# Five loops over groups of edges written out, in a four-layer graph network

**Profiler page.** One profiled execution on the slowest core, in us unless ns is written; L12 is line 12 of the kernel. 1 busy time (PEld: TensorE's weight loads), 2 busy tenths in 40 slices (PEclk: granted clock), 3 DMA queues, 4 the chain that ended last, 5 costly groups with the idle time before them and its releaser, 6 DMA issues. The chain is left out here.

```text
span 9675.1 us, 192193 instructions
## 1 busy us (share of the span) xinstructions
PE 7379.3 (76%) x41668; PEld 6269.9 (65%) x41668; DVE 6534.4 (68%) x25462; ACT 3532.0 (37%) x10585; POOL 6196.3 (64%) x7538
## 2 busy tenths in 40 slices
PE   0305787777888888999989997788777777777776
PEld 0204677767777776777767776677666666666665
DVE  4405777777788886555566665566777777777773
ACT  0002233232333332555556664688322222222222
POOL 6877888888876662777647773344566666666650
PEclk9999888888889996999989997555677777777775
DMA  5332222222221121222212221111222222222220
GB/s 199 79 61 46 45 45 45 45 45 45 45 41 34 35 34 23 53 54 54 49 43 59 59 59 27 48 48 48 47 43 41 43 42 43 42 42 43 42 36 9
DMA packets 684781, 468.52 MB, mean 48 GB/s; under 512 B 312707, under 2 KB 641592, under 8 KB 684003
## 3 DMA queue, kind: packets, MB, share of 16 engines
q0 software_dynamic: 256000, 249.17, 14.5%
q1 hardware_dynamic: 418178, 188.98, 8.2%
q10 hardware_dynamic: 10078, 25.68, 0.7%
HBM read 364.19 MB, written 97.24 MB: 48 GB/s over the span
## 5 line engine op out<-in xcount | busy, mean ns | idle before, releaser
L1315 POOL DMA_INDIRECT l_edges_message<-target_table,l_edges_rows x880 | 1422.3, 1616 | 207.5 <-issue 202.2
L839 PE MATMUL l_edges_sums<-l_edges_prod,l_edges_hot 128*125 128x192 f32 (+1 forms) x7040 | 1173.3, 320 | 8.2 <-issue 7.7
L1304 POOL DMA_INDIRECT l_edges_message<-message_table,l_edges_rows x880 | 900.9, 1024 | 399.6 <-issue 366.9
L1585 ACT ACTIVATE l_edges_logits_turned<-l_edges_head_logits 12x256 bf16<-12x256 f32 (+1 forms) x440 | 163.9, 373 | 2604.8 <-PE l_edges_head_logits L1434 2604.8
L839 PEld LDWEIGHTS l_edges_sums<-l_edges_prod,l_edges_hot 128*125 128x125 f32 x7040 | 1088.4, 188 | 10.3 <-issue 10.3
L1394 PE MATMUL l_edges_turned<-k_consts,l_edges_tensor_product 128*128 128x128 f32 x5280 | 797.1, 301 | 376.7 <-DVE l_edges_tensor_product L1688 190.0
L749 POOL DMA_INDIRECT l_edges_message<-message_table,l_edges_rows x880 | 871.6, 990 | 257.3 <-issue 209.5
L1328 POOL TENSOR_SCALAR l_edges_hot<-k_consts,l_edges_rows 128x125 f32<-128x125 f32 x880 | 613.3, 704 | 658.8 <-issue 652.2
L1420 PE MATMUL l_edges_dense<-l_edges_dense_v,l_edges_tensor_turned 128*128 128x128 f32 x5280 | 976.0, 335 | 0.0
L1394 PEld LDWEIGHTS l_edges_turned<-k_consts,l_edges_tensor_product 128*128 128x128 f32 x5280 | 668.1, 155 | 448.7 <-issue 447.0
L1420 PEld LDWEIGHTS l_edges_dense<-l_edges_dense_v,l_edges_tensor_turned 128*128 128x128 f32 x5280 | 908.7, 246 | 72.3 <-issue 61.7
(11 more groups left out here) (370 smaller groups left out, 18141.6 us busy)
## 6 DMA issues: line engine op xcount, KB each, us to landing
l_edges_rows<-rows_by_dst SPq DMA_DIRECT2D x660, 90.0 KB
l_edges_message<-message_table,l_edges_rows POOLq DMA_INDIRECT x1760
rows_by_dst<-front_pad_d SPq DMA_DIRECT2D x20, 990.0 KB, 17.3
l_radial_rows<-rows_by_dst SPq DMA_DIRECT2D x220, 90.0 KB
place_row_buffer<-in_edge_rows_dram SPq DMA_DIRECT2D x50, 328.1 KB
rows_by_src<-front_pad_s ACTq DMA_DIRECT2D x20, 759.0 KB
l_edges_rows<-rows_by_src SPq DMA_DIRECT2D x220, 69.0 KB
l_edges_message<-target_table,l_edges_rows POOLq DMA_INDIRECT x880, 3.5
```

Source lines behind the costliest of these rows:

```text
L839: last = pe.matmul(out[0:PB, bank, col:col + n], hot[b][:, u, y, :], m, start=u == 0, stop=u == 1, skip_group_check=True)
L1304: pool.indirect_dma_start(out=msg[s][:, u, :], out_offset=None, in_=k.table, in_offset=bass.IndirectOffsetOnAxis(ap=rows[s][:, u, R_SRC:R_ ...
L1315: pool.indirect_dma_start(out=msg[s][:, u, :], out_offset=None, in_=k.table_dst, in_offset=bass.IndirectOffsetOnAxis(ap=rows[s][:, u, R_DS ...
```

**Starting point.**

| | us |
|---|---|
| median of 3 runs (lowest, highest) | 9690.01 (9680.76, 9693.28) |
| the profiled execution | 9676.98 |
| its span | 9675.1 |

**Reference program.**

```python
h = jnp.maximum(_layernorm(x, axis=-1), 0.0)
x = x + _L0_gnn_ref(h, ...)          # attention, 4 heads
...                                  # layers 1 and 2 in the same way:
    w = silu(edge_scalars @ fc_w1 * _inv(R)) @ fc_w2 * _inv(FC_HID)
    es, ev = h_s[edge_src], h_v[edge_src]
    ...                              # products of w, es, ev and edge_attr
    agg_s = jax.ops.segment_sum(mid_s, edge_dst, num_segments=n) * inv_nn
x = x + _L3_gnn_ref(h, ...)          # attention, 8 heads
    h = silu(_ln(h @ rw2 + rb2, rg2, rbe2)); w = h @ rw3 + roff     # radial network
    amax = segment_max(a, edge_dst); a = jnp.exp(a - amax[edge_dst])
    ns = segment_sum(vs * a[..., None], edge_dst)
```

**Change tried.**

`steps` no longer uses `Fori`: the bodies are written out for all 220 groups and the groups that drain the pipeline. The group number g is then always a Python integer: every wait is on a constant, addresses of the DMAs are constants, and the conditions on the first groups (`past`, `group`, `later`) are decided while the program is built. The increments of `gate`, `sp_gate`, `pe_gate` and `dve_gate`, which nothing waits for and which stood between the waits and the first instruction of a stage, are gone, with their semaphores. The order of the stages on each engine, the buffers and the values waited for are as before.

```diff
     g = ring * j + (c - lag)
-    if isinstance(g, int) and not 0 <= g < count:
+    if not 0 <= g < count:
         return None
     return g, (c - lag) % ring, j + (c - lag) // ring
 def past(g, n):
-    return g >= n if isinstance(g, int) else True
+    return g >= n
 def steps(eng, body, lag, ring=RING, count=NG, part=None, until=0):
-    first = -(-(lag + ring) // ring)
-    for j in range(first):
-        for c in range(ring):
-            body(j, c)
-            if part:
-                part(j, c)
-    if part:
-        with eng.Fori(first, until) as j:
-            for c in range(ring):
-                body(j, c)
-                part(j, c)
-        first = until
-    with eng.Fori(first, count // ring) as j:
-        for c in range(ring):
-            body(j, c)
-    for i in range(count - count % ring, count + lag):
+    for i in range(count + lag):
         body(i // ring, i % ring)
+        if part and i // ring < until:
+            part(i // ring, i % ring)
...
 (late_edges, GpSimd and TensorE; the same in radial_hidden and attention_edges)
                     pool.wait_ge(row_in[s], r * 16 + 16)
                     if past(g, RING):
                         pool.wait_ge(multiplied, (g - RING) * 5 + 5)
-                    pool.sem_inc(gate, 1)
                     for u in range(2):
                         pool.indirect_dma_start(
...
                     pe.wait_ge(copied, g + 1)
-                    pe.sem_inc(gate, 1)
                     pe.matmul(p1[s % 2][0:64, 1, :], fc1, feat[s % 2][:], start=True, stop=True)\
...
 (attention_edges, VectorE)
                     if n % 2 == 0:
                         dve.wait_ge(spread, g * PAIRS + n // 2 + 1)
-                        dve.sem_inc(dve_gate, 1)
...
 def later(g, n):
-    return min(g + n, NG) if isinstance(g, int) else g + n
+    return min(g + n, NG)
```

More of the change, by code:

```diff
@@ L433, in __init__ @@
         self.evacs, self.products, self.outs = evacs, products, outs
-        self.staged, self.turned, self.copied, self.multiplied, self.stored, self.gate = (
-            k.sem(n) for n in ("staged", "turned", "copied", "multiplied", "stored", "gate"))
+        self.staged, self.turned, self.copied, self.multiplied, self.stored = (
+            k.sem(n) for n in ("staged", "turned", "copied", "multiplied", "stored"))
         self.stage = [k.sb(f"stage{c}", [PB, width]) for c in range(2)]
@@ L468, in body @@
                     pe.wait_ge(self.copied, evacs * b - evacs)
-                pe.sem_inc(self.gate, 1)
                 for n, (lo, hi) in enumerate(self.slices):
@@ L716, in late_edges @@
         gathered = [k.sem(f"gathered{s}") for s in range(RING)]
-        (cleared, hots, turned, copied, hidden, silued, weighed, multiplied, summed, added, gate,
-         compared, tanhed, sp_gate) = (
+        (cleared, hots, turned, copied, hidden, silued, weighed, multiplied, summed, added,
+         compared, tanhed) = (
             k.sem(n) for n in ("cleared", "hots", "turned", "copied", "hidden", "silued", "weighed",
-                               "multiplied", "summed", "added", "gate", "compared", "tanhed",
-                               "sp_gate"))
+                               "multiplied", "summed", "added", "compared", "tanhed"))
         view = rows_dram.rearrange("(g p u) w -> g p u w", p=128, u=2)
@@ L730, in body @@
                     sp.wait_ge(turned, g - RING + 1)
-                    sp.sem_inc(sp_gate, 1)
                     sp.wait_ge(gathered[s], r * 32)
-                sp.sem_inc(sp_gate, 1)
                 sp.dma_start(rows[s][:], view[ds(g, 1)].rearrange("a p u w -> p (a u) w"))\
@@ L950, in radial_hidden @@
         out_done = [k.sem(f"out_done{s}") for s in range(RING)]
-        turned, copied, ones, gate, sp_gate = (
-            k.sem(n) for n in ("turned", "copied", "ones", "gate", "sp_gate"))
+        turned, copied, ones = (
+            k.sem(n) for n in ("turned", "copied", "ones"))
         mul, cent, squared, vard, powed, normed, flipped, affined, silued = (
@@ L1218, in attention_edges @@
          squashed, logited, turned2, evac2, valued, spread, maxed, renewed, fetched, argued, exped,
-         weighted, summed, added, gate, rowed, log_turned, dve_gate, pe_gate,
-         sp_gate, parted, prepared, padding) = (
+         weighted, summed, added, rowed, log_turned, parted, prepared, padding) = (
             k.sem(n) for n in (
@@ L1224, in attention_edges @@
                 "spread", "maxed", "renewed", "fetched", "argued", "exped", "weighted", "summed",
-                "added", "gate", "rowed", "log_turned", "dve_gate", "pe_gate",
-                "sp_gate", "parted", "prepared", "padding"))
+                "added", "rowed", "log_turned", "parted", "prepared", "padding"))
         view = k.by_dst.rearrange("(g p u) w -> g p u w", p=128, u=2)
@@ L1363, in front @@
                     pe.wait_ge(copied, NF * g)
-                pe.sem_inc(pe_gate, 1)
                 if first:
```

**Outcome.** New time over old: 0.9669, so faster.

| | before | after |
|---|---|---|
| median us (lowest, highest) | 9691.65 (9680.76, 9694.6) | 9371.11 (9355.45, 9377.21) |
| ratio, 95% interval | | 0.9669 [0.9652, 0.9686] |
| span of the profiled execution | 9675.1 | 9353.4 |

The written-out kernel is 3.3% faster, about 320 us. Where they come from is read off VectorE's timeline: in each loop, the distance from its first product of the first group to that of the last one.

A forecast was written before the change was run, and what follows sets the result against it. The attention loops were taken as bound by a VectorE, TensorE and GpSimd cycle, none full, broken once per round. Savings of 120 + 100 + 80 + 30 + 40 = 370 us took 9690 to 9320 us, range 9060 to 9580.

The forecast's parts named there:

- the returns: Attention loops of layers 3 and 0: about 34 loop returns each, at 3.5 and 2.9 us, saving 120 and 100 us.
- layers 1 and 2: Loop return hidden behind TensorE's queue, busy 96% and 100%; only 30 us counted for tighter boundaries between stages.
- the radial loop: Radial network: its loop returns more often but is short; 40 us saved, an estimate without a profile row.
- the arithmetic and the increments: Layer 0, GpSimd: a third to a half of 200.5 us idle before gathers and scatters goes, about 80 us.
- The rival: Whole kernel: instruction fetch lags, 2 us a group, about 11500 us; mild form 0.5 us, 9870 us; slower 0.10.

**Why the prediction was right, and which terms were off.**

**The main cause.** The two attention loops run at the pace of VectorE's program, and the loop form cost it time in which it did no work: a break of 3.1 us at each return, and register arithmetic inside every group. With VectorE's program alone written out in those loops the kernel took 9436 us, 246 of the 320 us gained. With every engine but VectorE written out it took 9681 us, nothing gained (ratio 1.0 [0.9991, 1.001]). The rest is the increments, of all engines: the kernel with every engine written out and all increments put back took 9464 us, no better than VectorE alone written out, and without them it takes 9371 us.

**By kind of overhead** there are three parts of like size. Rounds of 66 groups instead of 6, which save 31 of 33 returns in each attention loop on VectorE and keep the arithmetic, gained 128 us. Putting all increments back into the written-out kernel cost 92 us; VectorE's alone cost 26. What is left for the register arithmetic is about 100 us (320 - 128 - 92). VectorE alone written out gained 118 us more than the long rounds did (246 - 128), which fits. Both are differences, no run had the arithmetic alone, and they assume that the parts add. Taking only the increments out of the loop form was not tried.

**The direction and the total** were right: 9320 us forecast, 9371 measured, inside 9060 to 9580. The terms were not, and that the total came so near is in part luck: the returns were put 92 us too high, layers 1 and 2 and the radial loop 68 too high, the arithmetic and the increments 112 too low.

- *The returns, 220 us forecast, 128 measured.* The step that failed was to charge every return its whole idle time, 34 x 3.5 us in layer 3 and 34 x 2.9 in layer 0. Measured over the 31 returns saved, one is worth 78.4 / 31 = 2.5 us in layer 3 and 36.4 / 31 = 1.2 us in layer 0. While VectorE stood still, the gathers that feed its next product caught up. With only a prefetch hint added to each round, VectorE's breaks in 1900 us of layer 0 fell from 73.2 to 4.3 us and its waits for gathered rows rose from 117.3 to 161.0: 44 of 69 us were given back. In 2000 us of layer 3 the long rounds took 80 us of breaks away and gave back 23.
- *Arithmetic and increments, 80 us forecast and on GpSimd in layer 0 alone, 192 measured* (320 - 128, by difference). The step that failed was to put them on GpSimd, taken to be nearly full. It was busy for 75% of layer 0's loop, VectorE for 80%, and with every engine but VectorE written out that loop gained 13 us. The sum slipped as well: a third to a half of the 200.5 us is 67 to 100 us, but for a window of 1900 us; over the loop's 2904 us it is 102 to 153. What VectorE lost was in rows that the forecast did not use. In layer 0 it stood under "issue" ahead of the maxima, 84.5 us in 142 groups, and is 38.0 us in 151 in the written-out kernel. In layer 3 it was labelled as waits for ScalarE and TensorE, 98 us in 171 groups; in the written-out kernel it is 23 us in 184, with the same work on those engines, and the first of the maxima starts before the ScalarE instruction it was put down to has ended. VectorE computed its counts and addresses from the loop register there: some 24 register operations a group by its trace, 4 in the written-out kernel, and two increments a group in layer 0, four in layer 3.
- *Layers 1 and 2, 30 us forecast, none measured* (952.5 to 952.6 us, 953.1 to 953.1 us). TensorE is busy 96% and 100% of the time there, and what was removed did not change the time. The argument was right and should have been taken at its word.
- *The radial loop, 40 us forecast without a row, 1.9 measured.* Its return is no break: behind the closing branch VectorE's sequencer pauses 0.23 us there, against 2.8 and 3.1 us in the attention loops. Its body on VectorE is 88 instructions, in layers 1 and 2 it is 66 and 77, and in the attention loops 490 and 481. TensorE was busy 639 of 720 us there, at a granted clock of 0.50 (1.2 GHz).
- *The rival, a fetch that can't keep up with code read only once,* did not happen. The instruction queues moved 9.96 MB instead of 4.69, the loops of layers 1 and 2 took the same time to 0.1 us, and in layer 3's loop VectorE had 5 idle stretches over 2.2 us, where it had 36 before.

**What the break is.** With a prefetch hint at the top of each round and nothing else changed, the breaks in 2000 us of layer 3 went from 87.4 to 13.4 us and the kernel gained 107 us. Without the hint each of the 66 returns has an instruction packet starting in the gap behind VectorE's branch; with it none has. So the return waited for code. The Trainium skill, "Runtime: NRT & Kernel Launch", section "Instruction fetch mechanics", says that an engine holds two blocks of 256 instructions (TensorE 2048 instructions), fetches ahead in sequence only, and stalls on a taken branch whose target it does not hold. The runs agree on the stall: VectorE's bodies of 481 and 490 instructions break, and its bodies of up to 88 do not; in the three loops with these the instruction queues move nothing at all. ScalarE's bodies of 109 and 141 instructions pause 0.2 us at a return; in the run with rounds of 66 groups, where they are over 1100, they pause 2.4 to 2.6 us. That a body of under 512 breaks could be because it lies across three blocks; no run shows where the blocks begin. The hint goes beyond what the page says: with it the code is there before the branch. The Trainium skill, "Advanced Engine Details and Errata", section "Control Flow Timing", gives about 108 ns for a compare-and-branch; the trace records VectorE's with 73 ns in the attention loops. Either way the branch itself is the small part of the 3.1 us.

**What to carry to other kernels.**

Write out, or hint, first the engine that sets the pace, and only loops whose body on that engine is long; here the loop form cost nothing on the other engines taken together, nor behind a full TensorE. Take from a periodic break only what the waits behind it won't take back. And ask of every wait whether the instruction it is put down to belongs to the group that is waited for; where it does not, suspect the waiting engine's own register arithmetic and increments.

**What the runs showed that was not expected.**

- A standalone semaphore increment is not free on the pacing engine: VectorE's, two a group in layer 0 and four in layer 3, cost 26 us over 440 groups, about 26 us / 1320 = 20 ns each. By the idle time before the maxima, 0.267 against 0.165 us with four of them, it is about 25 ns. All increments of all engines together cost 92 us, 0.21 us a group.
- Writing out the other engines' programs cost some 30 us in layer 3's loop, twice: 35.6 us with VectorE still in its loop and 32.2 with VectorE written out, all increments in place. The cause is open.
- A one-line prefetch hint gained 107 us (ratio 0.9891 [0.9874, 0.9907]), 84% of what the removal of nearly all returns gained, with one more instruction in VectorE's body.
- Straight code read once showed no price in the loops of layers 1 and 2: 5.3 MB more through the instruction queues, at 0.5% of the DMA engines' time in all, and layers 1 and 2 the same to 0.1 us.
